# In four of six slots the projection for the unit two ahead is issued before the convolution, and its padded copy leaves before the layout transfers

## The diff under test

In slots 1, 3, 4 and 5 the projection of the unit two ahead (all eight planes) is issued before the slot's convolution on TensorE and on ScalarE. In slots 0 and 2 it stays behind the convolution. On the DMA queue `replicate` is cut in two: `pad_out`, the store of the padded buffer, and `replicate`, the wide load. In the four slots `pad_out` stands before the slot's layout transfers (and in slot 3 before the load of the next image); the wide load stays behind them, since it overwrites the replica that the slot's convolution reads. No instruction is added or taken away on the engines.

```diff
+        AHEAD = (1, 3, 4, 5)
 # SyncE
-            def replicate(i, u):
+            def pad_out(i, u):
                 n = NU // 2 * i + u // 2
                 sp.wait_ge(pj_freed, i * (NU * NG) + (u + 1) * NG)
                 wait_count(sp, rep_in[u % 2], n * NREP)
                 sp.dma_start(dram["padded"][u % 2]..., qpad[:, u % 2, ...]).then_inc(padded_out[u % 2], 16)
+            def replicate(i, u):
+                n = NU // 2 * i + u // 2
                 sp.wait_ge(padded_out[u % 2], (n + 1) * 16)
                 wait_count(sp, cv_filled, i * (NU * NG) + (u - 1) * NG)
...
                 for u in range(NU):
-                    lay_out(i, u)
+                    following = u + 2 < NU or nxt
+                    if following and u in AHEAD:
+                        pad_out(*unit_at(i, u + 2))
                     if u == 3 and nxt:
                         sp.wait_ge(pj_filled, i * (NU * NG) + NU * NG)
                         sp.dma_start(x1[:], dram["x1"][i + 1]).then_inc(x_in, 16)
-                    if u + 2 < NU or nxt:
+                    lay_out(i, u)
+                    if following and u not in AHEAD:
+                        pad_out(*unit_at(i, u + 2))
+                    if following:
                         replicate(*unit_at(i, u + 2))
 # TensorE, and the same on ScalarE
                 for u in range(NU):
+                    following = u + 2 < NU or nxt
                     if u == 0 and not prev:
                         product(i, 0, range(DG))
+                    if following and u in AHEAD:
+                        project(*unit_at(i, u + 2))
                     for j in range(NG):
                         convolve(i, u, j)
...
                     for c in range(NG):
-                        if u + 2 < NU or nxt:
+                        if following and u not in AHEAD:
                             project(*unit_at(i, u + 2), [c])
```

More of the change, by code:

```diff
@@ L666, in store_y @@
                 sp.dma_start(image_of(dram["y"], at)[:, :, span], q[:, 2:4, span]).then_inc(y_out, 16)
-            replicate(0, 0)
-            replicate(0, 1)
+            for u in range(2):
+                pad_out(0, u)
+                replicate(0, u)
             for i in range(NIMG):
```

## What the kernel has to compute

```python
# x: (8, 256, 48, 48) float32
def _L1_conv_ref(x, w_qkv, w_dw, w_pw, w_proj, bn_gamma, bn_beta):
    residual = x
    qkv = jnp.einsum('oc,bchw->bohw', w_qkv, x)                     # 768 channels
    qkv_ms = jnp.concatenate([qkv, _aggreg(qkv, w_dw, w_pw)], axis=1)  # 5x5 depthwise, then 8x8 per group
    out = _relu_linear_att(qkv_ms)
    out = jnp.einsum('oc,bchw->bohw', w_proj, out)
    mean = jnp.mean(out, axis=(0, 2, 3), keepdims=True)
    var = jnp.var(out, axis=(0, 2, 3), keepdims=True)
    out = (out - mean) * jax.lax.rsqrt(var + EPS_BN)
    return out * bn_gamma[None, :, None, None] + bn_beta[None, :, None, None] + residual

def _relu_linear_att(qkv):      # per head of 8: q = relu, k = relu, v1 = (v, 1)
    vk = jnp.einsum('bhdn,bhen->bhde', v1, k)
    out = jnp.einsum('bhde,bhen->bhdn', vk, q)
    return out[:, :, :-1] / (out[:, :, -1:] + EPS_ATT)
```

## The kernel as it stood

| | before |
|---|---|
| median of 3 runs | 2550.32 us (2545.62 to 2550.75) |
| profiled execution: its own time / its span in the profile | 2549.62 us / 2547.8 us |
| mean granted TensorE clock | 0.952 |
| TensorE matmul busy | 2276.8 us (89%) |
| ScalarE / VectorE / GpSimd busy | 913.8 us / 856.4 us / 214.4 us |
| convolution matmuls (L715), 4608 | 629.5 us, 417 ns each; idle before them 46.7 us |
| projection matmuls (L696), 1536 | 388.4 us, 409 ns each |
| ScalarE evacuation of a convolution piece (L928) | 413 ns each |
| VectorE normalization after a spread (L1097) | 550 ns each |
| replica load, 2599.5 KB, from issue to landing | 10.3 us |
| padded store, 1300.0 KB, from issue to landing | 6.0 us |

### One profiled run, no edit

The page is one execution under the profiler, slowest core; times in us unless marked ns, Lnnn a source line. Parts: engine busy times, 40 slices in busy tenths (PEclk is TensorE's granted clock), DMA queues, the critical chain, the costliest instruction groups (busy, mean ns, idle before and its releaser), DMA issues. The chain is left out here.

```text
span 2547.8 us, 36171 instructions
## 1 busy us (share of the span) xinstructions
PE 2276.8 (89%) x13760; PEld 1638.0 (64%) x13760; DVE 856.4 (34%) x1340; ACT 913.8 (36%) x1957; POOL 214.4 (8%) x207
## 2 busy tenths in 40 slices
PE   7999989996899999899989989998998999999730
PEld 6888889886665666566656656665665666666410
DVE  5666767666101321141122114112211411321352
ACT  4443444342333333323423332343333234333142
POOL 2223321222000000000000000000000000000000
PEclk9999999998999999999999999999999999999865
DMA  2111011102657646554744664464466446645668
GB/s 97 75 75 43 33 75 75 75 38 81 238 191 249 225 155 242 202 186 147 239 159 162 238 222 156 170 230 168 166 229 225 158 167 214 221 160 204 251 267 363
DMA packets 130817, 437.60 MB, mean 172 GB/s; under 512 B 6224, under 2 KB 105168, under 8 KB 112464
## 3 DMA queue, kind: packets, MB, share of 16 engines
q1 hardware_dynamic: 129488, 416.22, 45.8%
q0 software_dynamic: 1152, 18.87, 1.7%
HBM read 260.29 MB, written 174.78 MB: 171 GB/s over the span
## 5 line engine op out<-in xcount | busy, mean ns | idle before, releaser
L715 PE MATMUL cv<-work,wc 128*64 128x288 f32 x4608 | 629.5, 417 | 46.7 <-issue 46.7
L715 PEld LDWEIGHTS cv<-work,wc 128*64 128x64 f32 x4608 | 306.8, 137 | 286.2 <-issue 90.4
L1077 DVE TENSOR_TENSOR wc<-pwe,dwe 128x512 f32<-128x512 f32 x288 | 181.1, 686 | 847.6 <-PE cv L715 832.1
L696 PE MATMUL pj<-x,wqkv 128*128 128x288 f32 x1536 | 388.4, 409 | 22.1 <-DMA x<-scratch_x 22.1
L928 ACT ACTIVATE work<-cv 128x288 f32<-128x288 f32 x384 | 158.4, 413 | 572.5 <-PE cv L715 572.5
L696 PEld LDWEIGHTS pj<-x,wqkv 128*128 128x128 f32 x1536 | 289.6, 191 | 110.1 <-issue 35.4
L909 ACT COPY work<-pj 128x288 f32<-128x288 f32 x384 | 153.9, 401 | 289.4 <-PE pj L696 289.3
L732 PE MATMUL vk<-kvT 128*128 128x129 f32 x1248 | 202.4, 285 | 9.2 <-ACT kvT L945 4.9
L753 PE MATMUL tr<-ident,work 128*128 128x128 f32 x1248 | 199.8, 285 | 11.8 <-issue 10.3
L753 PEld LDWEIGHTS tr<-ident,work 128*128 128x128 f32 x1248 | 140.3, 143 | 93.2 <-issue 89.4
L732 PEld LDWEIGHTS vk<-kvT 128*128 128x128 f32 x1248 | 164.3, 191 | 24.6 <-ACT kvT L945 9.8
(11 more groups left out here) (104 smaller groups left out, 2878.2 us busy)
## 6 DMA issues: line engine op xcount, KB each, us to landing
work<-scratch_padded SPq DMA_DIRECT2D x48, 2599.5 KB, 10.3
scratch_padded<-work SPq DMA_DIRECT2D x48, 1300.0 KB, 6.0
scratch_phases<-work SPq DMA_DIRECT2D x96, 576.0 KB, 3.3
work<-scratch_phases SPq DMA_DIRECT2D x64, 576.0 KB, 4.6
x<-scratch_x SPq DMA_DIRECT2D x9, 2304.0 KB, 10.2
scratch_x<-xs SPq DMA_DIRECT2D x8, 2304.0 KB, 7.2
q<-scratch_phases SPq DMA_DIRECT2D x32, 576.0 KB, 4.6
xs<-in_x SPq DMA_DIRECT2D x7, 2304.0 KB, 8.7
```

The costliest lines, as they stand in the source:

```text
L696: mm = nc.tensor.matmul(pj[:, c % 2, :PLANE], wqkv[:, kc, u, :], x1[:, kc, c * PLANE:(c + 1) * PLANE], start=(kc == 0), stop=(kc == CT - 1))
L715: mm = nc.tensor.matmul(cv[64 * b:64 * b + 64, j % 2, :PLANE], wc[:, 2 * j + b, dy].rearrange("p c o -> p (c o)"), window, start=(dy == 0) ...
L1077: op = nc.vector.tensor_tensor(wc[:, blocks, dy], pwe[:, u, blocks].rearrange("p g (c o) -> p g c o", o=1).to_broadcast([P, HB, DIM, NG]), ...
```

## Expected

TensorE was taken to bound the looped images. Newly uncovered waits made it 29 us slower, shorter stops at the jump gave back 24 us: 5 us slower, 2555 us, range 2535 to 2575.

## On the chip

Run time went up by 0.86%.

| | before | after |
|---|---|---|
| median | 2548.62 us (2545.62 to 2550.75, 4 runs) | 2570.15 us (2566.79 to 2574.32, 4 runs) |
| profiled execution: its time / its span | 2549.62 / 2547.8 us | 2568.61 / 2566.8 us |
| TensorE matmul busy | 2276.8 us | 2288.5 us |
| convolution: idle before it | 46.7 us in 5 waits | 24.5 us in 10 waits |
| projection: idle before it | 22.1 us | 41.1 us |

The changed kernel is slower: the ratio to before is 1.0086, with a 95% interval from 1.0066 to 1.0106. That is 21.5 us by the medians.

What follows compares the result with a forecast made beforehand.

Steps and rivals of the forecast that it cites:

- TensorE bounds the images, and no convolution waits for a replica: Looped images: TensorE sets the time, idle almost only five times, 46.7 us; sending a replica earlier frees nothing by itself.
- The five stops are the loop's jump: Before the convolution opening a looped image: 46.7 us in five waits are the jump back over images 1 to 6.
- 4.1 us an image of newly uncovered waits, 29 us: TensorE waits the projection used to cover: slot 4 1.5 us, slot 5 1.0, slot 1 1.0, slot 3 0.6; seven images.
- Over half of the stops' 42 us comes back, 24 us: At the jump: at best gap 9.3 to 2.35 us and slow first piece gone, 5 x 8.4 us; 24 us taken.
- the slow first piece: First convolution piece after the jump, 3.15 against 1.68 us; at best this excess goes too.

## Review

### Why the prediction was right in direction and wrong in size

The forecast was 2555 us, slower than before by 5 us, within a range of 2535 to 2575; measured was 2570.15 us, slower by 21.5, which is 5 us from the upper end of the range. The direction had been given a chance of 0.40 against 0.34 for faster, so that it came true says little for the forecast. The main cause of the slowdown is that TensorE, which sets the pace, now stands still at four places of every image, because the projection that used to stand there, and covered the wait for another engine, was moved away. With the loop written out in both kernels, so that no jump mixes in, the change costs 37.0 us (2531.11 against 2494.13), 28 of them in images 1 to 6. The shorter stop at the loop's jump gives about 16 us of that back.

- **"TensorE bounds the images, and no convolution waits for a replica": confirmed.** With the loop written out and the DMA queue untouched, the stop at the head of the images vanished, and the time fell from 2549.62 to 2494.13 us.
- **"The five stops are the loop's jump": confirmed by the same run.** In the changed kernel a stop even falls between the second and the third matmul of a piece, where no semaphore is awaited. The traces show what arrives there: in each of the five stops before, two blocks of instructions of 16 KB are moved, the first from 0.6 to 1.0 us after TensorE has run out of work, the second 5.4 to 6.2 us behind it, and TensorE goes on 1.6 to 1.8 us after the second has landed. In the first stage one block lands 1.7 to 1.8 us before the end of each of the two stops. So the stops look like a wait for code, though no run changed the fetch alone. The Trainium skill (Advanced Engine Details and Errata, section Control Flow Timing) gives about 51 ns for a branch and about 108 ns for a compare-and-branch. The stops measured here are far longer, 2.35 us a jump in the first stage and 9.3 us in this one, and the measurement decides. By the section ISA Cache of the same page of the Trainium skill, TensorE holds 128 KB of instructions, and a line of 16 KB has 256 of them. An estimate from that: a looped image's 1284 matmuls and as many weight loads are ten blocks, 160 KB, more than TensorE holds, so that code would have to be fetched again at each pass. The trace agrees: the instruction queue moved 10 blocks in an image with the loop written out, and 13 in a looped one, from the head of one image to the head of the next.
- **"4.1 us an image of newly uncovered waits, 29 us": the mechanism was right, the term too small.** In slot 4 TensorE waits 1.66 us for ScalarE's query copies (forecast 1.5), in slot 5 0.63 us (1.0), in slot 1 0.76 us for VectorE's last normalizations (1.0), in slot 3 0.61 us for an evacuation (0.6). That is 3.66 us of idle time, but with the loop written out an image takes 217.70 instead of 212.96 us: 4.7 us. The other 1.0 us is in the matmuls themselves: the same 1286 of an image keep TensorE busy for 212.36 us instead of 211.36, at a granted clock of 1.00 in both. A part of it is seen where the stream starts again (one projection 2.10 + 6.09 us in two parts, 7.93 in one). Over images 1 to 6 that makes 28 us.
- **Left out: image 0.** The forecast charged it as any other image. It has no output projection in slot 3, so the projection in front of slot 4 waits 7.27 us for the input of image 1, and that projection then takes 9.99 us instead of 7.93. Not all of this is new: before, image 0 stood still for laid-out data twice for 5.2 us, after the change once for 7.7 us. With the loop written out image 0 costs 7.0 us, and image 7 another 1.8; the forecast had counted seven images alike. With image 0 alone put back into the old order the kernel took 2563.61 us.
- **"Over half of the stops' 42 us comes back, 24 us": too much by 7.5 us, and for another reason.** The forecast was that only the layout transfers would stand beside the jump, and that the slow first piece might go; the share of somewhat over half had no row behind it. The idle time did fall, from 9.3 to 4.9 us a jump. But the low clock stayed: after the stop ten matmuls of a piece took 3.04 us and the next piece 2.00, where 1.68 is usual, and the granted clock was 0.50 over the first 3 us, the lower of its two levels, as after the stop before. From the head of an image to its fourth convolution piece TensorE takes 8.48 us with the loop written out. Behind a jump, without idle time, it takes 2.3 us more on average before and 2.7 us more in the changed kernel, so nothing of what the clock costs came back. Written out, the loop is worth 55.5 us to the kernel before (2549.62 - 2494.13) and 39.0 us to the changed one (2570.15 - 2531.11): 11.1 against 7.8 us a jump, 16.5 us for five.

The sum from the runs is 37.0 - 16.5 = 20.5 us, against 21.5 measured; it is taken from three sets of runs in which the kernel before took 2547.82 to 2549.62 us, so 1 us means nothing. The forecast's sum was 29 - 24 = 5. Both terms erred to the same side, by 8 us each, and only the width of the range held the result.

The stretch of one stop before, and of one in the changed kernel (busy us of TensorE, weight loads, VectorE, ScalarE and GpSimd with counts, then granted clock, DMA share, GB/s):

```profile
1278.20:1288.20 10.00, 0.06 (x1) 0.00 (x0) 0.00 (x0) 0.40 (x1) 0.00 (x0) 0.70 0.66 215
```

```profile
1294.50:1300.10 5.60, 0.78 (x5) 0.20 (x5) 1.39 (x3) 0.37 (x1) 0.00 (x0) 0.81 0.72 230
```

The DMA engines are about as busy beside the shorter stop (0.72) as beside the longer (0.66), so the length isn't explained by their mean load alone. The start of the first instruction block explains more. Before, it started 0.8 us on average after TensorE had run out of work; in the changed kernel it started 1.8 us ahead of that. From its start until TensorE is back for good, two matmuls included, it takes 8.5 us before and 7.4 after. So of the 3.7 us between the two kernels 2.6 are the earlier start, and only 1.2 can be a faster fetch. Whether lighter DMA traffic made that 1.2 us isn't shown.

What sets the start stays open. The stop was 6.4 us idle with only slot 5 moved, 7.2 with only slots 1, 3 and 4 moved, and 4.9 with all four. With all four moved but image 0 in the old order it was 6.0, though the loop's code and its transfers were those of the changed kernel. So the order of the transfers beside the jump can't be all of it.

### What to carry to other kernels

Where one engine sets the pace, look for the work that stands between a producer and the wait for it: moving it earlier gains nothing if its result was never awaited, and it uncovers every wait that it used to fill, in this case at four places an image. Price such a move per place (which engine is behind there, and by how much), add what the restart of the stream costs, and look at the first image by itself, since it lacks the work that covers the others. A stop once per loop pass with no semaphore behind it is worth a look at the profile's instruction queue and a test with the loop written out: here that was worth 55.5 us, more than any order of the work that was tried.

### What the runs showed of the hardware that was not expected

- A jump back on TensorE stopped it for 2.35 us in the first stage, where the page of the profile before shows the DMA engines at 0 to 2 tenths, and for 4.9 to 9.3 us in the second, where it shows 4 to 7; the whole price with the low clock behind it was 11.1 us before.
- Each stop before ended 1.6 to 1.8 us after a 16 KB block of instructions had landed, in both stages. A looped image moved 13 such blocks, a written-out one 10.
- The stop can be in two parts, 1.10 and 3.72 us, with two matmuls between.
- The idle time at the jump moved with the order of the work: it was shorter by 2.9 us a jump with slot 5 alone moved, by 2.2 with slots 1, 3 and 4, by 4.4 with all four. It also moved from 4.9 to 6.0 us when image 0, outside the loop, was alone put back into the old order.
